# Small attention: score stacks of 51 rows in each half of the array, one head by keys beside another by queries, stacks built through DRAM

## What was changed

- The stack of a head has 48 rows of products, 51 with the maxima, and stands in rows 0 to 50 of the array's height for an even head, in rows 64 to 114 for an odd one; the six products are in another order. Wq and Wk are rearranged at the start so that even heads lie in the upper 64 channels.
- TensorE issues, per slot, the scores by keys of one head and the scores by queries of a head of the other half, alternately (`slot`), where before it issued them one after the other over the full height.
- The parts are written once to DRAM and read back in 14 transfers an item; the maxima go in two transfers.
- All work of `between` stands after the second slot of each group of four, where before it was spread over the slots; both halves of `weigh` are issued together.
- Taking v out of `ps_q` goes from VectorE to ScalarE; the bias of v is folded into that of the output at the start. The places of ScalarE's and VectorE's other copies move.

The diff, cut to its core:

```diff
...
 
 HEADS_B, DH_B = 16, 8
 
-PAIRS = ((0, 0), (0, 1), (1, 0), (1, 1), (0, 2), (2, 0))
-
-
-M_ROW = 65
-STACK = M_ROW + 3
+PAIRS = ((0, 2), (0, 0), (0, 1), (1, 0), (1, 1), (2, 0))
+SPLIT = 3
+
+
+STACK_RUNS = (((0, 0, 0, 3), (3, 1, 0, 2), (5, 2, 0, 1)), ((0, 2, 0, 1), (1, 0, 1, 2), (3, 0, 1, 2), (5, 0, 0, 1)))
+
+
+PRODUCTS = DH_B * len(PAIRS)
+STACK = PRODUCTS + 3
...
@@ -954,33 +961,47 @@
             @block.sync
             def _(sp):
                 def load(q, j):
-                    wait(sp, v_done, q - 3)
+                    wait(sp, st_done, H * (q - 4))
                     sp.dma_start(slab[j][:], d["xnT"][:, bass.ds(q * T, T)]).then_inc(slab_in[j], 16)
 
                 def stack(q, j):
 
 
                     sp.wait_ge(parts_ready, q + 1)
-                    for s_, pair in enumerate(PAIRS):
-                        for z, (dst, part) in enumerate(zip((qs[j], ks[j]), pair)):
-                            sp.dma_start(dst[8 * s_:8 * s_ + 8, :, :], parts[j % 2][:, part, z, :])\
-                              .then_inc(stack_in[j], 16)
+                    kept = d["f_parts"][j]
+                    sp.dma_start(kept.rearrange("n r t -> r n t"), parts[j % 2][:].rearrange("p n z t -> p (n z) t"))\
+                      .then_inc(parts_out, 16)
+                    sp.wait_ge(parts_out, 16 * (q + 1))
+                    for a in range(2):
+                        for z, (dst, runs) in enumerate(zip((qs[j], ks[j]), STACK_RUNS)):
+                            half = kept.rearrange("(n z) (a c g) t -> z a n c (g t)", z=2, a=2, g=H // 2)[z, a]
+                            for first, part, step, count in runs:
+                                rows = slice(64 * a + 8 * first, 64 * a + 8 * (first + count))
+                                source = half[part:part + count] if step else over(half[part], count, 0)
+                                sp.dma_start(dst[rows, :, :], source).then_inc(stack_in[j], 16)
 
                 def maxima(q, j):
                     sp.wait_ge(mT_ready, q + 1)
-                    sp.dma_start(qs[j][M_ROW:STACK, :, :], mT[j][:]).then_inc(max_in[j], 16)
-
...
                 for q in range(4):
+                    sp.wait_ge(ones_filled, 2 * q + 2)
                     stack(q, q)
                 maxima(0, 0)
+                sp.wait_ge(v_done, 1)
                 load(4, 0)
...
+                def values(q, j):
+                    act.wait_ge(v_done, q + 1)
+                    wait(act, o_done, 4 * (q - 1))
+                    nc.scalar.activation(v[j % 2][:, :, :, 0:8],
+                                         ps_q[:, 0:2 * D].rearrange("p (r h c) -> p r h c", r=2, c=8), ACT.Copy)\
+                      .then_inc(v_ready, 1)
...
                 turned(0, 0)
 
                 def step(m, j):
@@ -1087,30 +1114,23 @@
                         for k in range(4):
                             if exists(m):
                                 exp(m, g, k)
-                            if (g, k) == (0, 1) and exists(m - 2):
+                            if (g, k) == (0, 2) and exists(m - 1):
+                                take(m - 1, j + 1, 1)
+                            if (g, k) == (0, 2) and exists(m - 2):
                                 back(m - 2)
-                            if (g, k) == (1, 0) and exists(m + 4):
+                            if (g, k) == (0, 3) and exists(m + 4):
                                 project(m + 4, j)
-                            if (g, k) == (1, 1) and exists(m - 1):
-                                take(m - 1, j + 1, 1)
-                            if (g, k) == (2, 1) and exists(m + 1):
+                            if (g, k) == (2, 2) and exists(m):
+                                take(m, j, 0)
+                            if (g, k) == (2, 3) and exists(m + 1):
                                 turned(m + 1, (j + 1) % 4)
-                            if (g, k) == (3, 1) and exists(m):
-                                take(m, j, 0)
+                            if (g, k) == (3, 3) and exists(m + 1):
+                                values(m + 1, (j + 1) % 4)
 
                 rounds(act, step)
 
             @block.vector
             def _(dve):
-                def values(q, j):
-                    dve.wait_ge(v_done, q + 1)
...
-                    if h == 0:
+                    nc.vector.tensor_copy(mparts[j % 2][:, :, :, 0, :], nmax[j % 2][:]).then_inc(mpart0, 1)
+
+                def maximum(q, j, i):
+                    dve.wait_ge(s_done, H * q + i + 1)
+                    if i == 0:
                         wait(dve, mparts_ready, q - 1)
-                    nc.vector.tensor_reduce(nmax[j % 2][:, :, h], ps_s[h % 2][:].rearrange("p (r k) -> p r k", r=2),
+                    h = i ^ 1
+                    nc.vector.tensor_reduce(nmax[j % 2][:, :, h % 2, h // 2],
+                                            ps_s[i % 2][:].rearrange("p (r k) -> p r k", r=2),
                                             AX_X, ALU.max, negate=True).then_inc(max_done, 1)
 
...
@@ -1171,14 +1197,12 @@
                                 maximum(*near(2), 4 * g + k)
                             if (g, k) == (0, 0) and exists(m + 1):
                                 first_max_part(*near(1))
-                            if (g, k) == (1, 2) and exists(m + 4):
+                            if (g, k) == (1, 0) and exists(m + 4):
                                 first_part(*near(4))
-                            if (g, k) == (1, 3) and exists(m - 2):
+                            if g in (1, 2) and k == 3 and exists(m - 1):
+                                divide(m - 1, g - 1)
+                            if (g, k) == (2, 0) and exists(m - 2):
                                 output(m - 2)
-                            if g in (2, 3) and k == 1 and exists(m - 1):
-                                divide(m - 1, g - 2)
-                    if exists(m + 1):
...
+                def slot(m, j, i):
+
+                    q, jq = (m + 2, (j + 2) % 4)
+                    if exists(m):
+                        if i == 0:
+                            loaded(pe, max_in, m, j, MAXIMA)
+                        wait(pe, exp_done, H * m + i - 1)
+                    if exists(q):
+                        if i == 0:
+                            loaded(pe, stack_in, q, jq, STACKED)
+                        wait(pe, max_done, H * q + i - 1)
+                    h_t, h_s = i, i ^ 1
                     for r in range(2):
-                        last = nc.tensor.matmul(ps_s[h % 2][:, r * T:(r + 1) * T], qs[j][0:M_ROW, h, r * P:(r + 1) * P],
-                                                ks[j][0:M_ROW, h, :], start=True, stop=True)
-                    last.then_inc(s_done, 1)
-
-                def by_keys(m, j, h):
-                    if h == 0:
-                        loaded(pe, max_in, m, j)
-                    wait(pe, exp_done, H * m + h - 1)
+                        rows, cols = slice(r * T, (r + 1) * T), slice(r * P, (r + 1) * P)
+                        if exists(m):
+                            k_t = slice(64 * (h_t % 2), 64 * (h_t % 2) + STACK)
+                            last_t = nc.tensor.matmul(ps_t[i % 2][:, rows], ks[j][k_t, h_t // 2, cols],
+                                                      qs[j][k_t, h_t // 2, :], start=True, stop=True)
+                        if exists(q):
+                            k_s = slice(64 * (h_s % 2), 64 * (h_s % 2) + PRODUCTS)
+                            last_s = nc.tensor.matmul(ps_s[i % 2][:, rows], qs[jq][k_s, h_s // 2, cols],
+                                                      ks[jq][k_s, h_s // 2, :], start=True, stop=True)
+                    if exists(m):
+                        last_t.then_inc(st_done, 1)
+                    if exists(q):
+                        last_s.then_inc(s_done, 1)
+
+                def weigh(m, j, g):
+                    pe.wait_ge(exp_done, H * m + 4 * g + 4)
+                    if g == 0:
+                        pe.wait_ge(v_ready, m + 1)
+                    if g % 2 == 0:
+                        wait(pe, o_ready, 2 * m - 1 + g // 2)
+                    first = (g % 2) * T
                     for r in range(2):
-                        last = nc.tensor.matmul(ps_t[h % 2][:, r * T:(r + 1) * T], ks[j][:, h, r * P:(r + 1) * P],
-                                                qs[j][:, h, :], start=True, stop=True)
-                    last.then_inc(st_done, 1)
-
-                def weigh(m, j, g, r):
-                    if r == 0:
-                        pe.wait_ge(exp_done, H * m + 4 * g + 4)
-                        if g == 0:
-                            pe.wait_ge(v_ready, m + 1)
-                        if g % 2 == 0:
-                            wait(pe, o_ready, 2 * m - 1 + g // 2)
-                    first = (g % 2) * T
-                    for k in range(4):
-                        last = nc.tensor.matmul(ps_o[g // 2][32 * k:32 * k + 32, first:first + T],
...
```

(107 more changed lines are left out.)

38 lines of the change are left out of this document (12 added, 26 removed).

## The program it belongs to

```python
def _attention(x, Wq, bq, Wk, bk, Wv, bv, Wo, bo):       # x: (32, 256, 128), H = 16, dh = 8
    q = (x @ Wq + bq).reshape(b, s, H, dh)
    k = (x @ Wk + bk).reshape(b, s, H, dh)
    v = (x @ Wv + bv).reshape(b, s, H, dh)
    scores = jnp.einsum('bqhd,bkhd->bhqk', q, k) / math.sqrt(dh)
    attn = jax.nn.softmax(scores, axis=-1)
    out = jnp.einsum('bhqk,bkhd->bqhd', attn, v).reshape(b, s, d)
    return out @ Wo + bo
```

## Where the time went without the edit

| what | value |
|---|---|
| time of the program, median of 3 (range) | 2753.52 us (2752.18 to 2790.39) |
| profiled execution: its own time, its span | 2755.66 us, 2753.9 us |
| busy over the span: PE, DVE, ACT, POOL | 80%, 64%, 49%, 39% |
| the attention of the change, about | 482 to 1110 us of the span, steady from about 620 to 1050 |
| steady stretch 700 to 800 us, busy: PE, PEld, DVE, ACT, POOL | 96.59, 54.90, 73.71, 65.31, 24.73 us |
| the same stretch: granted TensorE clock, DMA share, transfer rate | 1.00, 0.52, 57 GB/s |
| waits in 620 to 1020 us: ACT exponential for PE, DVE maximum for PE | 134.6 us, 88.3 us |
| waits in 620 to 1020 us: PE for the rows of maxima (DMA) | 10.1 us in 17 waits |
| stack transfers an item | 12 of 64 KB, one of 24 KB for the maxima |

### One profiled run, no edit

How to read it: one execution, slowest core, us unless ns; L and a number is a source line. 1 busy time by engine, 2 the same in 40 slices (tenths; PEclk the granted TensorE clock), 3 DMA queues, 4 the chain that set the end, 5 groups by cost and what they waited for, 6 DMA issues and landing times. The chain is left out here.

```text
span 2753.9 us, 60218 instructions
## 1 busy us (share of the span) xinstructions
PE 2191.8 (80%) x19568; PEld 1691.0 (61%) x19568; DVE 1774.3 (64%) x3990; ACT 1352.2 (49%) x4273; POOL 1083.2 (39%) x1317
## 2 busy tenths in 40 slices
PE   2748922399999999236999999999999999899910
PEld 2428921045555554225888888888888887799910
DVE  3426754457777774557777777777777776566658
ACT  3203334056666666323555555555555555455533
POOL 1274651212222220214666666633333333455623
PEclk8878965579999999668999999999999999999965
DMA  7617734435555551210000000000000000677774
GB/s 163 130 51 220 243 102 131 45 38 57 56 55 56 55 56 16 72 31 19 22 20 22 19 19 20 19 6 4 4 4 4 4 2 2 195 225 223 226 208 128
DMA packets 196486, 204.54 MB, mean 74 GB/s; under 512 B 18225, under 2 KB 160689, under 8 KB 196273
## 3 DMA queue, kind: packets, MB, share of 16 engines
q1 hardware_dynamic: 183088, 176.00, 29.3%
q0 software_dynamic: 13312, 27.49, 2.8%
HBM read 118.33 MB, written 59.15 MB: 64 GB/s over the span
## 5 line engine op out<-in xcount | busy, mean ns | idle before, releaser
L1616 POOL TENSOR_TENSOR a_prob<-a_prob,a_rec 128x256 f32<-128x256 f32 (+1 forms) x512 | 411.2, 821 | 515.7 <-DVE a_rec L1724 515.7
L1651 ACT ACTIVATE a_prob<-a_ps_s,a_nmax 128x128 f32<-128x128 f32 (+1 forms) x1024 | 416.6, 423 | 230.7 <-DVE a_nmax L1712 230.7
L1129 DVE TENSOR_REDUCE f_nmax<-f_ps_s 128x2 f32<-128x512 f32 x512 | 338.8, 689 | 130.6 <-PE f_ps_s L1203 126.3
L1055 ACT ACTIVATE f_prob<-f_ps_t 128x512 f32<-128x512 f32 x512 | 299.6, 602 | 204.4 <-PE f_ps_t L1212 199.1
L1791 PE MATMUL a_ps_s<-a_kT,a_qT 64*128 64x128 f32 (+1 forms) x2048 | 280.2, 371 | 0.0
L597 POOL DMA_INDIRECT scratch_outs<-y,places x224 | 229.3, 1023 | 86.6 <-issue 83.6
L1712 DVE TENSOR_REDUCE a_nmax<-a_ps_s 128x2 f32<-128x256 f32 (+1 forms) x512 | 260.1, 550 | 3.2 <-PE a_ps_s L1797 2.4
L1203 PE MATMUL f_ps_s<-f_ks,f_qs 65*128 65x256 bf16 x1024 | 208.2, 287 | 29.4 <-DVE f_nmax L1129 17.9
L626 ACT ACTIVATE w_hi<-w 128x512 fp32r<-128x512 f32 x112 | 70.7, 631 | 314.0 <-DMA w<-in_w 313.5
L1808 PE MATMUL a_ps_t<-ident,a_prob 128*128 128x128 f32 x1536 | 221.0, 280 | 3.4 <-ACT a_probT L1660 2.0
L1212 PE MATMUL f_ps_t<-f_qs,f_ks 68*128 68x256 bf16 x1024 | 202.5, 280 | 22.8 <-DMA f_qs<-f_mT 17.8
(11 more groups left out here) (235 smaller groups left out, 4957.0 us busy)
## 6 DMA issues: line engine op xcount, KB each, us to landing
w<-in_w SPq DMA_DIRECT2D x112, 578.0 KB, 4.3
scratch_rows<-pad SPq DMA_DIRECT2D x28, 520.0 KB
xr<-scratch_rows SPq DMA_DIRECT2D x112, 130.0 KB, 2.3
f_qs<-f_parts SPq DMA_DIRECT2D x192, 64.0 KB
f_ks<-f_parts SPq DMA_DIRECT2D x192, 64.0 KB
scratch_xnT<-xnT_b SPq DMA_DIRECT2D x16, 256.0 KB, 2.0
scratch_x_rows<-x SPq DMA_DIRECT2D x4, 1024.0 KB, 5.5
f_slab<-scratch_xnT SPq DMA_DIRECT2D x32, 128.0 KB, 2.1
```

The costliest lines, as they stand in the source:

```text
L1055: nc.scalar.activation(prob[g % 2][:, k, :], ps_t[h % 2][:], ACT.Exp).then_inc(exp_done, 1)
L1129: nc.vector.tensor_reduce(nmax[j % 2][:, :, h], ps_s[h % 2][:].rearrange("p (r k) -> p r k", r=2), AX_X, ALU.max, negate=True).then_inc(ma ...
L1616: last = nc.gpsimd.tensor_tensor(cols, cols, over(rec[p % 2][:, q, :], (q + 1) * P, 2), ALU.mult)
L1651: last = nc.scalar.activation(prob[p % 4][:, h, cols], ps_s[p % 2][:, h, cols], ACT.Exp, bias=nmax[p % 2][:, q, h:h + 1], accum_out=sums[p ...
```

## On the chip

Run time went up by 1.1%.

The changed kernel takes 2782.22 us (median of 20 runs, 2775.13 to 2792.36), the kernel before 2755.12 us in 20 runs beside them: ratio 1.0108, 95% interval 1.0091 to 1.0125. The profiled execution has a span of 2777.3 us against 2753.9. The forecast was 2768 us.

What follows compares the result with a forecast made beforehand. TensorE, 97% busy, bounded the kernel before; afterwards slots 8.9, blocks 7.5 and copies 1.2 us made 17.6 us an item against 16.8. Some 30 items added 25 us, 10 might return: 2768 us, range 2690 to 2840.

Steps and rivals of the forecast that it cites:

- Halved score time: Scores of each slot: two heads side by side halve its 0.44 us, saving 3.5 us an item.
- Given back as waiting: Slots around each block: TensorE waits for reductions, 2.2 us per four slots, 8.9 us an item; item 17.6 against 16.8 us.
- ScalarE's copies: Copies of 0.61 us put between exponentials delay the fourth slot in two groups, about 1.2 us an item.
- the blocks: TensorE's other work after each group's second slot: four products with v, projections and transposes, 7.5 us an item together.
- the sum: Steady items: 17.6 us against 16.8, 25 us more over some 30 items, of which 10 us may return.
- the transfers and the fill: Stack transfers and start of the program: cheaper transfers and a shorter fill may return 10 us.
- The way to the other side: Steady items: waits and blocks overlap better, 14.3 us an item, bounded by VectorE; program near 2680 us.

## Looking back

### Why the prediction was right in its mechanism and short in its sum

**The main cause of the slowdown.** Putting all other TensorE work into one block after the second slot of a group makes TensorE wait, with only two score buffers, for the reductions and exponentials of the slots around it: in 400 us it stood idle for 98.0 us before its scores, nearly all of it for those two, where before it stood idle for about 13 us. That swallows the score time that was saved and half a microsecond more: TensorE's work of an item fell from 16.3 to 13.0 us, the item at full clock rose from 16.9 to mostly 17.4 us. On top, with these waits the granted clock fell to half for part of every fourth item or so, which then takes 18.9 us, and for most of the tail. The attention became 30.1 us longer: 10.9 us shorter in the fill (up to the first item's maxima), 23.4 us longer over the 31 items, 17.6 us longer in the tail (after the last item's maxima).

**Halved score time: right.** The prediction said that two heads side by side would save half of a slot's 0.44 us. In the trace both scores of a slot start together, and two slots issued together follow one another at 0.23 us. TensorE's work of an item, which it put at about 12.5 us, measured 13.0. The Trainium skill, TensorE: Matmul & The Clock Gate, "Part 3: Packing small matmuls — row/col tiling", says that matmuls in different row groups of the array run concurrently; the trace agrees, with both starts at 764.81 us.

**Given back as waiting: right, and near in size.** The prediction put four slots from the end of a block to the start of the next at 2.2 us, 1.2 us an item more for ScalarE's copies, 7.5 us for the blocks, and an item at 17.6 us. In an item of the changed kernel at full clock (782.35 to 799.82 us) the four groups take 2.73, 2.13, 2.46 and 2.23 us, 9.55 us together against its 10.1, and the blocks 7.92 us: 17.47 us. That the block is what does it, and not the transfers, is shown by these runs. With half of the stack reads left out (the odd heads' rows stay zero), an item with the block stays at 17.3 to 17.9 us at full clock and the program at 0.998 of the time before; with the work spread over the slots as well it takes 15.2 us and the program 0.968. With the maxima on a queue of their own, an item with the block stays at 17.3 to 17.8 us. In the kernel before, the block alone made an item 17.63 us instead of 16.9. With the block alone undone, all reads in place, the ratio fell from 1.0108 to 1.003, and the gain lay in the tail (33.2 us instead of 49.5), not in the items.

**The step that failed: the sum had no term for the granted clock, and nothing for the tail.** It added 25 us for some 30 items and took 10 us off for the transfers and the fill, and the forecast lay 14.5 us above the time before; measured were 27.1 us. The fill did return 10.9 us. But the tail after the last maxima, for which the sum had nothing, grew by 17.6 us, from 31.9 to 49.5, because TensorE ran at 0.50 of its clock in most of it; with 56 useless matmuls added to keep it busy the tail ran at 1.00 and took 38.2 us. The items came out near the 25 us, at 23.4, but partly by luck. At full clock an item cost half a microsecond more than before, not 0.8, which is some 15 us for 31 items. The low clock made up for that: it brought the average item of the steady stretch to 18.0 us, and those 25 items were 27.3 us longer, while the first four were 4.3 us shorter. For the tail the clock is shown as the cause by the added matmuls; in the steady stretch no run kept TensorE busy in its waits, so there the link is read from the trace alone. One fall followed 898 to 900 us, in which TensorE was busy for 0.88 of 2 us; 908 to 910 us, with 0.86, was followed by none, so when it falls stays open. The Trainium skill, TensorE: Matmul & The Clock Gate, "A second HAM failure mode: psum-queue depth-cycling", describes a TensorE whose short idle times between groups of matmuls make its clock go back and forth; the trace agrees, with 0.91 for every fourth item or so. Before, TensorE was busy for 97% and the clock was 1.00.

**The way to the other side, and why it was closed twice.** The prediction named 14.3 us an item if the waits overlapped better. Spreading the work over the slots did bring an item's work to 14.6 us. But then the transfers came too late: an item stayed at 18.1 us, with TensorE waiting for the rows of maxima, 3.45 us in one item, and at 17.8 us with the maxima on their own queue, where it waited for the stacks instead (34.4 us in 11 waits of 400 us). The prediction had called the stack transfers cheaper; they use fewer DMA engines' time (share 0.24 against 0.52), but write, landing and fourteen reads form a chain of more than 12 us that can begin only when an item has ended and must be through one item later. A kernel with both bounds lifted, the work spread and half of the reads left out, took 2669.45 us, 0.968 of the time before; whether the same can be had with all of the reads was not tried.

**Two expectations on the way fell.** That spreading the work would by itself make the program faster, and that the late rows of maxima alone held the spread kernel: with those on another queue the wait moved to the stacks.

### What to carry to other kernels

When a change shortens one engine's work, ask which wait ends last afterwards: with two buffers, work gathered into one block turns saved time into waiting for the consumers of those buffers, and the same work spread between the producing steps hides it. Then look for the bound just behind, here a chain of transfers that has one item's time; only lifting both made an item shorter (15.2 us against 16.9). And add a term for TensorE's clock, in the tail above all: here TensorE went from 97% busy to about 75%, and it then ran part of its steady work, and most of the thin tail, at half speed.

### What the runs showed of the hardware that I had not expected

- The granted clock fell with no long idle time: from 896 to 900 us no wait of TensorE was above 0.60 us, it was busy for 2.77 of 4 us, and the next 4 us ran at 0.55 to 0.59. A stretch as idle at 908 us kept its clock. A few useless matmuls in the waits of the tail raised the clock of the tail from 0.50 to 1.00 and made it shorter (49.5 to 38.2 us).
- Rows of 4 KB read into 8 to 24 partitions moved slowly: with the work spread and the maxima on their own queue the transfer rate during the reads of an item was mostly 30 to 110 GB/s with a DMA share of 0.1 to 0.3, while the write of the same parts from 128 partitions, just before, moved 200 to 350 GB/s. Issuing the fourteen reads alone took 8.0 us; how much of the low rate is that, and how much the shape, was not separated.
- With both heads of a slot in the same half of the array, two slots in opposite halves issued one after the other still ran side by side (their eight matmuls start in four pairs, at 943.69, 943.81, 943.92 and 944.03 us), while a lone slot took 0.46 instead of 0.23 us. I had counted 1 to 1.8 us an item for that; it cost 2.9 us and more, with the granted clock at 0.92 or below; how much of it the clock took was not separated.
